# Skip term of a selective scan as a diagonal product, and the scaling of the gated values on VectorE alone

### Which function is being tuned?

```python
def mixer(hidden):                       # D = 2048 channels, N = 16 states
    ...
    state = dA * state + (d_t * u_t)[..., None] * B_t[:, None, :]
    y_t = einsum('bdn,bn->bd', state, C_t)
    ...
    y = ys + u * D_param                 # the skip term
    y = y * silu(gate)
    return y @ W_out.T

def ffn(x):                              # INTER = 2752
    h = silu(qlinear(x, w_gate)) * qlinear(x, w_up)
    return qlinear(h, w_down)            # qlinear rounds h to 8-bit codes, one scale for each token
```

### Which lines change?

In the mixer, ScalarE makes four 128x128 diagonals of D for each group (the identity times a channel's D), in the space of `soft`. TensorE multiplies each diagonal by u into `bank_m` as the first product of the bank, and the four transposes of `acc` become products with the identity that accumulate on top. `sum_y` is then a plain copy from the bank, and ScalarE does it; VectorE's `sum_y` is gone. In the last block VectorE scales both batches and makes the codes of batch 0, unrolled in Python where there was a loop on the chip; GpSimd scales nothing there, and a memset moves from GpSimd to VectorE.

```diff
+        skip_diag = [soft[:, j // 2, (j % 2) * P:(j % 2) * P + P] for j in range(GD)]
...
         # mixer, TensorE: turn_y
                 if j == 0:
                     pe.wait_ge(mac_done, mac(N * G + N - 1, ZT - 1))
                     pe.wait_ge(part_added, (N - 1) * (G + 1))
+                    pe.wait_ge(u_in, u_reloads(G))
+                    pe.wait_ge(diag_made, GD * (G + 1))
+                pe.matmul(bank_m[:, :], skip_diag[j], ubuf[:, j, :], start=True, stop=False)
                 for t in range(TT):
-                    last = pe.transpose(bank_m[:, t * P:t * P + P], acc[:, G % 2, t, j * P:j * P + P], ident[:, :])
+                    last = pe.matmul(bank_m[:, t * P:t * P + P], acc[:, G % 2, t, j * P:j * P + P], ident[:, :],
+                                     start=False, stop=(t == TT - 1))
...
         # mixer, ScalarE
+            def skip_diagonals(G):
+                act.wait_ge(y_sum, GD * G)
+                for j in range(GD):
+                    act.activation(skip_diag[j], ident[:, :], ACT.Copy, scale=col(C_D, GD * (G % GROUPS) + j))\
+                        .then_inc(diag_made, 1)
+
+            def sum_y(G, j):
+                i = GD * G + j
+                act.wait_ge(y_turned, i + 1)
+                if i >= 2:
+                    act.wait_ge(yT_stored[i % 2], 16 * (i // 2))
+                act.activation(y_out[:, i % 2, :], bank_m[:, :], ACT.Copy).then_inc(y_sum, 1)
...
                     if n == 0 and G >= 1:
+                        skip_diagonals(G - 1)
                         for j in gate_copies(G - 1, N):
                             gate_copy(G - 1, j)
+                    if G >= 1 and 2 <= n < 2 + GD:
+                        sum_y(G - 1, n - 2)
...
             for j in gate_copies(NG - 1, N):
                 gate_copy(NG - 1, j)
+            skip_diagonals(NG - 1)
             silu_gate(NG - 1)
+            for j in range(GD):
+                sum_y(NG - 1, j)
             wout_copy(TT - 1)
...
         # mixer, VectorE
-            def sum_y(G, j):
-                i = GD * G + j
-                dve.wait_ge(y_turned, i + 1)
-                dve.wait_ge(u_in, u_reloads(G))
-                if i >= 2:
-                    dve.wait_ge(yT_stored[i % 2], 16 * (i // 2))
-                dve.scalar_tensor_tensor(y_out[:, i % 2, :], ubuf[:, j, :], col(C_D, GD * (G % GROUPS) + j),
-                                         bank_m[:, :], ALU.mult, ALU.add).then_inc(y_sum, 1)
...
         # last block, GpSimd
-            def scale_hid(c, r=P):
-                v = hid[0:r, bass.ds(c, 1), L:2 * L]
-                pool.tensor_tensor(v, v, ih_row[0:r, L:2 * L].unsqueeze(1), ALU.mult).then_inc(q_scaled[1], 1)
-
-            pool.memset(code_d[:, INTER:OC * P], 0.0).then_inc(pad_made, 1)
             for k in range(SLOTS):
                 multiply(k)
-            pool.wait_ge(ih_kept, 2)
-            pool.wait_ge(peak_done, 2 * OC)
-            with pool.Fori(0, OC - 1) as c:
-                scale_hid(c)
-            scale_hid(OC - 1, OLAST)
...
         # last block, VectorE
+            dve.memset(code_d[:, INTER:OC * P], 0.0).then_inc(const, 1)
...
-            scale_hid(0)
-            hid_codes(0, 0, q0[:, 0:1, :])
-            with dve.Fori(0, OC - 2) as before:
-                scale_hid(before + 1)
-                dve.wait_ge(q_done[0], before + 1)
-                hid_codes(before + 1, 0, q_space(before, 0))
-            scale_hid(OC - 1, OLAST)
-            dve.wait_ge(q_done[0], OC - 1)
-            hid_codes(OC - 1, 0, q_space(OC - 2, 0), OLAST)
+            def scale_hid(c, b):
+                v = hid[0:rows(c), c, b * L:b * L + L]
+                dve.tensor_tensor(v, v, ih_row[0:rows(c), b * L:b * L + L], ALU.mult).then_inc(q_scaled[b], 1)
+
+            def hid_codes(c):
+                r = rows(c)
+                dve.wait_ge(q_scaled[0], c + 1)
+                if c >= 1:
+                    dve.wait_ge(q_done[0], c)
+                to = q_space(c - 1, 0)[0:r] if c else q0[0:r, 0:1, :]
+                dve.tensor_scalar(to, hid[0:r, c, 0:L].unsqueeze(1), ROUND, -ROUND, ALU.add, ALU.add)\
+                    .then_inc(q_done[0], 1)
+
+            for c in range(OC):
+                scale_hid(c, 0)
+                scale_hid(c, 1)
+                hid_codes(c)
```

More of the change, by code:

```diff
@@ L189, in mixer @@
         y_sum = sem("y_sum")
+        diag_made = sem("diag_made")
         wout_evac = sem("wout_evac")
@@ L1099, in _ @@
                         if j == 1:
-                            if G >= 1 and 2 <= n < 2 + GD:
-                                sum_y(G - 1, n - 2)
                             c = u_chunk_ready(G, n - 1)
@@ L1114, in _ @@
                 add_states(STEPS - 1, t)
-            for j in range(GD):
-                sum_y(NG - 1, j)
 def attend(nc, keep, x, yT_dram, attn_dram, ctx_in, scales, wq_dram, x2_dram):
@@ L1634, in feed_forward @@
         wd_plain = sem("wd_plain")
-        pad_made = sem("pad_made")
         wd_turned = sem("wd_turned")
@@ L1692, in turn_wd @@
                 if t == 0:
-                    sp.wait_ge(pad_made, 1)
+                    sp.wait_ge(const, 4)
                 sp.dma_start(wdT[:, 0:OC, t * P:t * P + P], code_d[:, :], transpose=True).then_inc(wd_turned, 16)
@@ L1813, in _ @@
                 load_wd(t)
-            act.wait_ge(const, 3)
+            act.wait_ge(const, 4)
             for k in range(SLOTS + 1):
@@ L1903, in _ @@
             dve.memset(peak[:, :], 0.0).then_inc(const, 1)
-            dve.wait_ge(const, 3)
+            dve.memset(code_d[:, INTER:OC * P], 0.0).then_inc(const, 1)
+            dve.wait_ge(const, 4)
             for k in range(SLOTS + 2):
```

### What did one profiled run look like?

One profiled execution on the slowest core, in us unless ns is written; L12 is line 12 of the kernel. 1 busy time (PEld: TensorE's weight loads), 2 busy tenths in 40 slices (PEclk: granted clock), 3 DMA queues, 4 the chain that ended last, 5 costly groups with the idle time before them and its releaser, 6 DMA issues. The chain is left out here.

```text
span 1700.5 us, 17655 instructions
## 1 busy us (share of the span) xinstructions
PE 1392.4 (82%) x5384; PEld 712.7 (42%) x5384; DVE 1346.4 (79%) x1642; ACT 908.5 (53%) x1314; POOL 971.1 (57%) x794
## 2 busy tenths in 40 slices
PE   6998676778878987668788778788889985999788
PEld 3443343444444444344444444444434442444333
DVE  6586699998898899999998989989148465777784
ACT  1211658657667755857767657655143122556640
POOL 0000778888787877989898898887100001333540
PEclk9999788889999988958999989999999996999899
DMA  7596232443442432433682682664482104589204
GB/s 269 200 346 251 90 126 95 167 141 104 155 155 99 166 105 94 148 94 118 229 257 90 230 259 81 240 205 155 173 308 100 50 25 138 128 179 216 59 0 173
DMA packets 155466, 264.36 MB, mean 155 GB/s; under 512 B 76560, under 2 KB 94096, under 8 KB 149552
## 3 DMA queue, kind: packets, MB, share of 16 engines
q1 hardware_dynamic: 151056, 236.27, 42.8%
q10 hardware_dynamic: 4320, 27.00, 4.4%
HBM read 207.60 MB, written 38.60 MB: 145 GB/s over the span
## 5 line engine op out<-in xcount | busy, mean ns | idle before, releaser
L1031 DVE TENSOR_TENSOR_SCAN hbuf<-decay,hbuf 128x512 f32<-128x512 f32 x512 | 610.8, 1209 | 50.0 <-ACT decay L757 50.0
L757 ACT ACTIVATE decay<-delta,chan_sb 128x512 f32<-128x512 f32 x512 | 348.2, 687 | 319.5 <-DVE hbuf L1031 318.2
L577 PE MATMUL turn<-ident,hbuf 128*128 128x128 f32 x2048 | 348.0, 301 | 207.0 <-DVE hbuf L1031 162.2
L577 PEld LDWEIGHTS turn<-ident,hbuf 128*128 128x128 f32 x2048 | 262.2, 154 | 486.2 <-DVE hbuf L1031 242.4
L1045 DVE SCALAR_TENSOR_TENSOR acc<-turn,pn,acc 128x512 f32<-128x512 f32 x360 | 262.1, 728 | 30.1 <-PE turn L577 28.6
L868 POOL TENSOR_TENSOR hbuf<-du,sx 128x512 f32<-128x512 f32 x172 | 213.0, 1272 | 1.9 <-DMA sx<-bt_scratch 1.9
L868 POOL TENSOR_TENSOR hbuf<-wout,sx 128x512 f32<-128x512 f32 x172 | 213.4, 1275 | 0.4 <-POOL wout L878 0.2
L889 POOL TENSOR_TENSOR acc<-acc,part 128x512 f32<-128x512 f32 x120 | 153.3, 1278 | 60.1 <-ACT part L767 58.2
L1731 PE MATMUL bank<-codes,wout 128*128 128x512 bf16 (+1 forms) x704 | 153.9, 382 | 1.0 <-PEq L1144 1.0
L559 PE MATMUL bank_g<-wout,codes 128*128 128x512 f32 x256 | 137.8, 625 | 0.8 <-DVE wout L968 0.8
L491 PE MATMUL bank_u<-wout 128*128 128x512 f32 x224 | 112.7, 623 | 3.1 <-DMA wout<-in_wu 2.2
(11 more groups left out here) (210 smaller groups left out, 2096.3 us busy)
## 6 DMA issues: line engine op xcount, KB each, us to landing
wout<-in_woutT SPq DMA_DIRECT2D x48, 512.0 KB, 4.4
sx<-bt_scratch SPq DMA_DIRECT2D x86, 256.0 KB, 3.7
codes<-in_wg SPq DMA_DIRECT2D x8, 2048.0 KB, 8.8
ubuf<-u_scratch SPq DMA_DIRECT2D x16, 1024.0 KB, 5.9
wout<-in_w_gate SPq DMA_DIRECT2D x26, 512.0 KB, 4.7
wout<-in_w_up SPq DMA_DIRECT2D x26, 512.0 KB, 4.0
raw_d<-in_w_down ACTq DMA_DIRECT2D x8, 1376.0 KB, 6.8
b_more<-bt_scratch SPq DMA_DIRECT2D x42, 256.0 KB, 3.5
```

What stands on the lines that cost most here:

```text
L577: last = pe.transpose(turn[t % 2][:, j * P:j * P + P], hbuf[:, s % 4, j, t * P:t * P + P], ident[:, :])
L757: act.activation(decay_bank[q % 2][:, :], delta[:, G % 2, j, :], ACT.Exp, scale=a_col(GD * (G % GROUPS) + j, n)).then_inc(dA_done, 1)
L1031: dve.tensor_tensor_scan(h, decay_bank[q % 2][:, :], h, 0.0, ALU.mult, ALU.add).then_inc(scan_done, 1)
```

### What were the times without the change?

| | before |
|---|---|
| median of 3 runs (lowest to highest), us | 1704.55 (1702.2 to 1712.32) |
| profiled execution, its own time / its span, us | 1702.31 / 1700.5 |
| mean granted TensorE clock | 0.922 of full speed |
| PE busy | 1392.4 us, 82% |
| VectorE (DVE) busy | 1346.4 us, 79% |
| ScalarE (ACT) busy | 908.5 us, 53% |
| GpSimd (POOL) busy | 971.1 us, 57% |
| mixer's scan stage, from the span's start | about 250 to 1200 us |
| codes and products of batch 0, last block | about 1601 to 1656 us |
| products of batch 1 | about 1656 to 1696 us |

### Did it help?

Change in run time: -1.4%.

| | before | after |
|---|---|---|
| median (lowest to highest), us | 1704.4 (1702.2 to 1712.32), 4 runs | 1681.38 (1675.03 to 1682.06), 4 runs |
| profiled execution, its own time / its span, us | 1702.31 / 1700.5 | 1682.06 / 1680.3 |
| mean granted TensorE clock | 0.922 | 0.937 |
| PE, DVE, ACT, POOL busy, us | 1392.4, 1346.4, 908.5, 971.1 | 1413.9, 1314.7, 934.4, 936.9 |

After to before is 0.986, with a 95% interval of 0.9828 to 0.9892: 23 us less by the medians, 20.2 us less in the two profiled executions. VectorE has 32 us less to do and GpSimd 34 us less; TensorE has 22 us more and ScalarE 26 us more.

A forecast was written before the change was run, and what follows sets the result against it. The prediction took VectorE to set the pace in the scan stage and TensorE to wait for VectorE's codes in the last stage. It summed 1704.5 - 14 + 2 - 9 = 1683.5 us, range 1672 to 1696.

The forecast's parts named there:

- TensorE waits in the last block for VectorE's codes, and VectorE alone can do both batches as fast as TensorE multiplies: 9 us: Last block, down projection of batch 0: TensorE's products wait 10.8 us for VectorE's codes; 9 us of that goes.
- 1.80 us for a chunk: Last block: VectorE with both batches takes 2 x 0.69 + 0.42 = 1.80 us for a chunk.
- 1.83 us: Last block: TensorE's eight products take 8 x 36.5 / 160 = 1.83 us, so it runs nearly without gaps.
- the loop's turnaround: Last block: with VectorE's order unrolled, the turnaround of its loop on the chip goes; no separate size given.
- What a chunk cost before, 1.275 + 0.840 us: Last block before the change: VectorE's cost for a chunk while GpSimd scales the other batch, 1.275 + 0.840 us.
- The sums leave VectorE, about 18 us: Scan stage: 30 skip sums, 22.1 us busy, leave VectorE; 28 of the 32 lie between scans, so about 18 us can go.
- 4 us off for decays that come later, because ScalarE copies and makes diagonals: Scan stage: ScalarE's added copies and diagonals make some decays later, taking 4 us off the gain.
- its losing case: Scan stage: copies and products delay decays or turns, 33 us against 18 us freed; last stage unchanged; about 1720 us; slower: 0.08.
- 14: Scan stage: net gain of 14 us, from about 18 us of sums freed and 4 us off for later decays.
- 2 us lost behind the last scan: After the last scan: four sums alternate with TensorE through one bank, and the added product in that chain loses 2 us.

### Why was the prediction right, and where its terms were not?

The main cause, outright: the kernel became 23 us faster (1704.4 to 1681.4 us) first because GpSimd no longer works on SBUF while VectorE scales and rounds. The last block's change alone, with the old mixer, took 1687.5 us against 1703.2 us, and with only GpSimd's scaling put back into the whole change the stretch of the last block from VectorE's first scaling to TensorE's first product of batch 1 was 54.8 us, against 54.9 us before and 43.2 us after. The rest is VectorE's sums, gone from between the scans: that stage became 9.4 us shorter in the two profiles.

- *TensorE waits in the last block for VectorE's codes, and VectorE alone can do both batches as fast as TensorE multiplies: 9 us.* Right in mechanism, a little small: 11.7 us, and 13.1 us in the kernels whose granted clock there (0.96) was near that of before (0.97). VectorE's pace had been put at 1.80 us for a chunk by adding durations. Neighbours overlap, and from start to start a chunk takes 1.54 us (1598.87 to 1600.41 us in the timeline below). TensorE's eight products had been put at 1.83 us from their busy time; where they run on end they take 1.75 us (19.27 us for 88 in the timeline of before, below). VectorE is well under that, so all of TensorE's gaps between chunks closed. The prediction also named the loop's turnaround as something to gain. It is worth nothing: with the loop kept, the stretch was 41.8 us.

- *What a chunk cost before, 1.275 + 0.840 us.* These means hide two states. Timeline of before (start, length, operation, count), while GpSimd scales, and behind it TensorE's line (its own timeline, 1600 to 1657 us) when GpSimd is through:

```profile
1609.47 7.62 POOL L1858 TENSOR_TENSOR hid<-hid,wout 128x512 f32 x5
...
1609.71 1.76 DVE L1924 TENSOR_TENSOR hid<-hid,wout 128x512 f32 x1
...
1611.62 1.25 DVE L1928 TENSOR_SCALAR hid<-hid  x1 [0.16 <-DVE hid L1924]
...
1612.80 1.76 DVE L1924 TENSOR_TENSOR hid<-hid,wout 128x512 f32 x1
...
1636.98 19.27 PE L1762 MATMUL bank<-wout,hid 128*128 x88 [0.32 <-DVE hid L1928]
```

  After, with GpSimd idle:

```profile
1598.87 0.42 DVE L1934 TENSOR_SCALAR hid<-hid 128x512 bf16<-128x512 f32 x1
1599.20 1.29 DVE L1926 TENSOR_TENSOR hid<-hid,wout 128x512 f32<-128x512 f32 x2
1600.41 0.42 DVE L1934 TENSOR_SCALAR hid<-hid 128x512 bf16<-128x512 f32 x1
```

  Before, one chunk of one batch took VectorE 3.09 us (1609.71 to 1612.80), about the length of two GpSimd operations (7.62 / 5 = 1.52 us each): the engines took turns, one operation each. GpSimd was through at about 1636 us and VectorE's operations then took 0.68 and 0.42 us, so the mean came out between. Of 22 chunks about 11 came at 3.09 us, 1.34 us slower than TensorE's 1.75 us. The Trainium skill, SBUF — State Buffer, section "SBUF: two separate sides", says that VectorE and GpSimd share one pair of ports as an exclusive lock held for a whole instruction, and that VectorE needs it in a two-port mode or, against a GpSimd operation that reads SBUF, with two SBUF inputs. The turns of 3.09 us agree; in which mode the rounding ran, no run shows.

- *The sums leave VectorE, about 18 us.* Right in size: VectorE's busy time between the scans fell by 17.7 us (914.8 to 897.1 us), and with the diagonal product left out and TensorE's transposes put back the scan stage gained 18 us (999.4 to 981.4 us). Some luck is in that figure: 3.7 us of waiting for a store to free the sums' buffer left VectorE too, and its wait for turned states rose by 3.5 us even so.

- *4 us off for decays that come later, because ScalarE copies and makes diagonals.* This is the step that failed, in its engine and its size. VectorE's wait for decays was 50.0 us before and 51.6 us after; ScalarE's copies fell into its gaps, and over half of the diagonals' 10.1 us into the place where it had waited for the gate's products (6.1 us of such waits before, 0.3 us after). In their place TensorE's part of a sum, which the prediction counted only behind the scans and, at 0.6 us at most for each sum, in its losing case, grew from 0.44 to 1.75 us. VectorE's wait for turned states rose from 28.4 to 40.0 us. With TensorE's new work taken out, the wait fell to 31.9 us and the kernel took 1671.1 us. So the scan stage gave 9.4 us (11.7 us in the mean of the three kernels that had the whole change in the mixer), not 14.

- *2 us lost behind the last scan.* 0.7 us, from the last scan to the context block's first product (48.3 to 49.0 us). TensorE's new work costs there: without it that took 46.7 us. But before, one of the four sums had waited 2.29 us for a store to free its buffer, and after, none of them did; and TensorE's mean granted clock there was 0.91 before and 1.00 after.

The terms were 14, 2 and 9 us and came out as 9.4, 0.7 and 11.7 us: the sum held because one was too large and one too small, and so far the agreement of the total is luck.

### What carries over to other kernels?

Where VectorE and GpSimd both work on SBUF, look at the minimum, median and maximum of an operation, not its mean: giving GpSimd's half of the scaling to VectorE doubled VectorE's count of scalings and shortened the whole, since each operation no longer waited for one of the other engine. When work moves off the engine that sets the pace, price it on the engine that takes it in the states where that engine has least to spare, here TensorE in the states with projections, where it had 0.47 us in the one looked at. Here an fp32 product is two instructions in the trace and a transpose one, and turning by four products with the identity took twice as long as four transposes (0.89 us against 0.44 us).

### What did the runs show of the hardware?

- VectorE's rounding reads a single tensor from SBUF and still took turns with GpSimd: 0.42 us alone, 1.25 us beside it. GpSimd was slower too, 1.52 us instead of the 1.27 us of its other products.
- In the scan stage the same two engines work side by side without turns: the scan, with one input in PSUM, takes 1.19 to 1.23 us in all its 512 executions, and GpSimd's product 1.27 us in the mean.
- Register addresses and a loop on the chip cost VectorE nothing here: a scaling took 0.681 us in the loop and 0.684 us unrolled, and the stretch 41.8 us either way at a granted clock of 0.96.
- Four fp32 transposes of 128x128 took TensorE 0.44 us from start to start, the same as four products with the identity 0.89 us, and one 128x512 product 0.86 us, at a granted clock of 1.00 (2.4 GHz).
